# Second layer's attention by single heads instead of pairs, with 32x32 transposes on VectorE and the product in two chunks

## Chip, cores and metric

One NeuronCore of a Trainium2 chip runs the whole program. The metric is the device time of one execution in microseconds; the median of three runs of the kernel before is 4250.5 us (4236.22 to 4250.78).

## What is computed

The reference is a two-layer network on x of 4 batches x 1024 tokens x 128 features. Each layer normalizes, runs an attention, normalizes again and runs a second block (experts in the first layer, local attention with an MLP in the second). The part that the change touches is the second layer's attention, 16 heads of 64 features, cut to its core:

```python
q = (x @ Wq).reshape(b, s, 16, 64); k, v likewise        # b = 4, s = 1024
scores = 0.125 * einsum('bqhd,bkhd->bhqk', q, k)
scores = scores - 50.0 * triu(ones((s, s)), k=1)          # a penalty, later keys are not cut off
attn = softmax(scores, axis=-1)
out = einsum('bhqk,bkhd->bqhd', attn, v).reshape(b, s, 1024)
return out @ Wr                                           # then x = x + ga * this
```

Since later keys are only penalized, all 1024 x 1024 scores of each of the 64 heads (4 batches x 16) are needed.

## The kernel before, in words

`program` calls the stages one after the other; each is a block of five instruction streams (TensorE `pe`, VectorE `dve`, ScalarE `act`, GpSimd `pool`, SyncE `sp`) that wait for each other by semaphores, and a stage begins when the one before has ended on all engines. PSUM has eight banks of 512 fp32 columns by 128 partitions.

`attention(nc, g, 1)` works by pairs of heads. A pair is two jobs (`TILES_OF`), each with four of the eight query tiles of 128 rows, for both heads, so a job has eight units `s` of 128 queries x 1024 keys. There are 64 jobs, `turns` runs `turn(J)` for J from 0 to 65, and in turn J the engines do the scores of job J and the transposes and products of job J - 1. The order is written out by hand: within unit `s` TensorE issues

- the scores of the unit (L1136): the queries and keys are split into a high and a low part of type fp32r, stacked in 128 rows (64 high, 64 low). Two matmuls, one with the stack and one with its halves exchanged (`q_turned`), give the sum of all four part products, for each of two banks: four matmuls of 128x128 by 512 columns;
- the transposes of one key tile of job J - 1 (L1147), eight 128x128 through the identity, into banks 4 and 5;
- the product with v of that key tile (L1163), the two heads side by side in the two column halves of the array (`tile_position=(0, row)`), fp32, each matmul as two instructions;
- sometimes an item in bank 7: projections of q, k and v of the next pair (L1090, L1094), the reciprocal sums turned to rows (L1108), or the output projection (L1115).

VectorE takes the row minimum of the scores (queries carry a factor -0.125): the columns before the diagonal tile by one reduction (L1210), the others with `causal_rows` added (L1225). It copies one head's transposes to SBUF (L1233), computes the low parts (L1189), scales the product (L1276) and adds the output to x (L1260). ScalarE computes exp(minimum - score) with the row sum (L1326), copies the other head's transposes (L1315), the high parts (L1294), v (L1300) and the sums (L1340). GpSimd exchanges the halves of the query stack (L1061) and gates the output weights (L1069). SP loads for each pair the tokens of its batch and its weights (L1003 to L1007).

Of the kernel before, what the change touches and what calls it, by code (L numbers as in the profile page):

```python
# [17 lines left out]
P = 128  # L18
# [6 lines left out]
PAIRS = BATCH * HEADS // 2  # L25
# [735 lines left out]
class Plan:  # L761

    JOBS = 2 * PAIRS
    TILES_OF = ((0, 3, 4, 7), (1, 2, 5, 6))
    ORDER = (3, 2, 1, 0)

    def __init__(self, layer):
        self.layer = layer
        self.causal = layer == 0
        self.rows = 32 if layer == 0 else 64
        self.group = 2 if layer == 0 else 1
        self.GROUPS = 8 // self.group  # L780
        self.prep = 0 if layer == 0 else 6
        self.total = 0
        self.index = {}
        for n in range(self.prep):
            self.index["prep", 0, n] = self.total
            self.total += 1
        for J in range(self.JOBS + 2):
            for s in range(8):
                for kind, job, n in self.items(J, s):
                    self.index[kind, job, n] = self.total  # L790
                    self.total += 1

    def steps(self, J):
        return self.TILES_OF[J % 2][-1] + 1 if self.causal else 8

    def step(self, J):

        return J // 2 * (self.steps(0) + self.steps(1)) + (J % 2) * self.steps(0)

    def width(self, J, i):  # L800
        return (self.TILES_OF[J % 2][i] + 1) * P if self.causal else SEQ

    def plain(self, J, i):

        tile = self.TILES_OF[J % 2][i]
        return max(0, tile - 1) * P if self.causal else tile * P

    def plains(self, J, u=0):

        if J < 0:  # L810
            return 0
        per = [sum(self.plain(j, self.ORDER[s // 2]) > 0 for s in range(8)) for j in range(2)]
        return J // 2 * sum(per) + (J % 2) * per[0] + sum(self.plain(J, self.ORDER[s // 2]) > 0 for s in range(u))

    def first(self, J, kt):

        return sum(tile < kt for tile in self.TILES_OF[J % 2]) * P if self.causal else 0

    def groups(self, J):

        return -(-self.steps(J) // self.group)

    def kts(self, J, m):

        return range(self.group * m, min(self.group * (m + 1), self.steps(J)))

    def product(self, J, s):

        if s % self.group:
            return None, None  # L830
        if s:
            return J - 1, s // self.group - 1
        return J - 2, self.groups(J - 2) - 1

    def items(self, J, s):

        out = []
        if s == 1 and 0 <= J - 2 < self.JOBS:
            out.append(("y", J - 2, 0))
        if s == 2 and 0 <= J - 1 < self.JOBS:  # L840
            out.append(("r", J - 1, 0))
        if self.prep and s in (3, 5, 7) and J < self.JOBS - 2:
            out.append(("prep", J // 2 + 1, 3 * (J % 2) + (s - 3) // 2))
        return out


def at(it, jj, f):

    if isinstance(it, int):
        return f(4 * it + jj)  # L850
    per = f(4 * 3 + jj) - f(4 * 2 + jj)
    return it * per + (f(4 * 2 + jj) - 2 * per)


def wait(eng, sem, it, jj, f):

    v = at(it, jj, f)
    if not isinstance(v, int) or v > 0:
        eng.wait_ge(sem, v)


def settle(eng, sem):

    eng.sem_inc(sem, 1)


def turns(eng, plan, turn):


    last = plan.JOBS // 4 - 1  # L870
    for jj in range(4):
        turn(0, jj, jj)
    with eng.Fori(1, last) as it:
        for jj in range(4):
            turn(it, jj, 8 + jj)
    for jj in range(6):
        turn(last, jj, 4 * last + jj)


def batch_of(it, jj):  # L880

    return (4 * it + jj) // 16 if isinstance(it, int) else (it * 4 + jj) // 16


def attention(nc, g, layer):
    plan = Plan(layer)
    tag = f"a{layer}_"
    rows = plan.rows
    SLOTS = 8
    LOADS = 16 * (2 * SLOTS + 4)  # L890
    JOBS = plan.JOBS
    stage_sems = []
    with ExitStack() as ctx:
        ctx.callback(give_back, nc, stage_sems)

        def sb(name, shape, dt=F32):
            return ctx.enter_context(nc.sbuf_tensor(tag + name, shape, dt))

        def sem(name):
            return kept(nc, stage_sems, tag + name)  # L900


        if layer == 0:
            q_stack = [[sb(f"q_stack{n}", [P, 2, SEQ], BF16)] for n in range(2)]
            toeplitz = [sb(f"toeplitz{n}", [P, 2, 2 * P]) for n in range(2)]
        else:

            q_stack = [[sb(f"q_stack{n}", [P, 2, SEQ], F32R), sb(f"q_turned{n}", [P, 2, SEQ], F32R)] for n in range(2)]
            causal_rows = sb("causal_rows", [P, SEQ])
            h_pair = sb("h_pair", [P, SEQ])  # L910
            w_qk = sb("w_qk", [P, 2, 2 * 64])
            w_q = sb("w_q", [P, 2 * 64])
            w_v = sb("w_v", [P, 2 * 64])
        k_stack = [sb(f"k_stack{n}", [P, 2, SEQ], F32R if layer else BF16) for n in range(2)]
        v = [sb(f"v{n}", [P, TB, 2, rows]) for n in range(2)]
        w_out_raw = [sb(f"w_out_raw{n}", [P, DIM]) for n in range(2)]
        w_out = [sb(f"w_out{n}", [P, DIM]) for n in range(2)]
        probs = [sb(f"probs{n}", [P, 2, 4, SEQ]) for n in range(2)]
        BUFFERS = 2 * plan.group
        turned = [[sb(f"turned{h}{n}", [P, BANK]) for n in range(BUFFERS)] for h in range(2)]  # L920
        plain_min = sb("plain_min", [P, 16])
        row_min = sb("row_min", [P, 16])
        row_sum = sb("row_sum", [P, 2, 8])
        inv_sum = sb("inv_sum", [P, 8])
        inv_wide = sb("inv_wide", [P, 4, 2, 64])
        inv_rows = sb("inv_rows", [P, BANK])
        out_T = [sb(f"out_T{n}", [P, BANK]) for n in range(2)]

        scores_bank = lambda s: g.ps[:, 2 * (s % 2):2 * (s % 2) + 2, :].rearrange("p a n -> p (a n)")
        turn_bank = [g.ps[:, 4, :], g.ps[:, 5, :]]  # L930
        out_bank = g.ps[:, 6, :]
        shared = g.ps[:, 7, :]

        scores_done = sem("scores_done")
        plain_done = sem("plain_done")
        min_done = sem("min_done")
        probs_done = sem("probs_done")
        turn_done = [sem(f"turn_done{h}") for h in range(2)]
        turned_out = [sem(f"turned_out{h}") for h in range(2)]
        product_done = sem("product_done")  # L940
        inv_done = sem("inv_done")
        wide_done = sem("wide_done")
        out_done = sem("out_done")
        item_done = sem("item_done")
        item_out = sem("item_out")
# [1551 lines left out]
```

## Time and profile before

| | us |
|---|---|
| median of three runs | 4250.5 (4236.22 to 4250.78) |
| profiled execution | 4225.78 |
| its span (first to last instruction) | 4223.8 |
| TensorE busy | 3724.4 (88%) |
| VectorE busy | 2953.0 (70%) |
| ScalarE busy | 2253.0 (53%) |
| GpSimd busy | 909.7 (22%) |

The profile is of one execution. Matmuls are pipelined, so their busy times overlap; the distance between two starts tells the pace. The second layer's attention is the stretch from 1178 to 3042 us. "Granted clock" is TensorE's clock as a share of 2.4 GHz; 0.50 is 1.2 GHz.

### The profile page before, as it was taken

Reading aid. Unit: us, or ns where it says so; the run is one execution under the profiler, and the core shown is the slowest. Engines: PE = TensorE matmul, PEld = TensorE weight load, DVE = VectorE, ACT = ScalarE, POOL = GpSimd, SP = SyncE. Lnnn points to the kernel's source line nnn. Section 1 sums busy time; section 2 is a strip of 40 time slices with the busy share of each in tenths; the row PEclk is TensorE's granted clock in tenths of the full one; section 3 lists DMA queues with packets and bytes.
Section 4 is the critical chain, followed back from the end, with each engine's and each line's share of the span. In section 5 each row is a group of like instructions: output and inputs, shape, how many; then the busy total and the mean of one; then the engine's idle time right before and its main releaser. Section 6 shows DMA issues by size and latency. Waiting matters only on the chain. (4 is left out here: it accounts for less than half of the span.)

```text
span 4223.8 us, 72356 instructions
## 1 busy us (share of the span) xinstructions
PE 3724.4 (88%) x22868; PEld 2437.8 (58%) x22868; DVE 2953.0 (70%) x7572; ACT 2253.0 (53%) x4575; POOL 909.7 (22%) x663
## 2 busy tenths in 40 slices
PE   6799999599969999999999999999858887588877
PEld 3455555388846666666666666666546663366652
DVE  4677776455657777777777777777668885588866
ACT  2355555333346666666666666666446663366643
POOL 0000000000010000000000000000058882388850
PEclk8799999699979999999999999999979999799988
DMA  3100000100000000000000000000000000000000
GB/s 132 51 22 19 22 24 9 36 0 0 0 23 8 16 15 15 15 15 15 7 15 15 15 15 15 15 7 15 1 23 1 1 0 5 23 2 1 0 6 20
DMA packets 44577, 67.57 MB, mean 16 GB/s; under 512 B 8323, under 2 KB 29963, under 8 KB 43724
## 3 DMA queue, kind: packets, MB, share of 16 engines
q1 hardware_dynamic: 44412, 65.54, 4.7%
q8 instruction: 83, 1.36, 0.1%
q14 instruction: 82, 0.67, 0.1%
HBM read 38.20 MB, written 10.53 MB: 12 GB/s over the span
## 5 line engine op out<-in xcount | busy, mean ns | idle before, releaser
L1326 ACT ACTIVATE a_probs<-ps,a_row_min 128x1024 f32<-128x1024 f32 x512 | 571.1, 1115 | 252.1 <-DVE a_row_min L1225 251.9
L1163 PE MATMUL ps<-a_turned,a_v 128*64 128x512 f32 x2048 | 552.1, 617 | 32.2 <-DVE a_out_T L1276 32.2
L1210 DVE TENSOR_REDUCE a_plain_min<-ps 128x1 f32<-128x896 f32 (+6 forms) x448 | 309.4, 691 | 345.8 <-PE ps L1136 330.3
L1315 ACT ACTIVATE a_turned<-ps 128x512 f32<-128x512 f32 x512 | 305.7, 597 | 447.8 <-PE ps L1147 447.0
L1147 PE MATMUL ps<-ident,a_probs 128*128 128x128 f32 x4096 | 530.4, 272 | 2.2 <-ACT a_probs L1326 1.1
L1147 PEld LDWEIGHTS ps<-ident,a_probs 128*128 128x128 f32 x4096 | 477.6, 141 | 76.3 <-DVE a_turned L1233 6.0
L1136 PE MATMUL ps<-a_k_stack,a_q_stack 128*128 128x512 f32 x1024 | 492.3, 481 | 3.5 <-ACT a_probs L1326 3.5
L731 ACT ACTIVATE a_probs_T<-ps 128x512 f32<-128x512 f32 x576 | 312.1, 595 | 251.3 <-PE ps L585 215.4
L1136 PE MATMUL ps<-a_k_stack,a_q_turned 128*128 128x512 f32 x1024 | 404.2, 395 | 0.0
L1225 DVE CUSTOM_DVE_ANT_0 ps<-ps,a_causal_rows,a_plain_min 128x128 f32<-128x128 f32 (+6 forms) x448 | 340.2, 759 | 86.2 <-DVE a_plain_min L1210 86.2
L1233 DVE COPY a_turned<-ps 128x512 f32<-128x512 f32 x512 | 351.5, 687 | 8.4 <-PE ps L1147 8.4
L673 DVE TENSOR_REDUCE a_maxima<-ps 128x1 f32<-128x512 f32 (+3 forms) x512 | 246.5, 503 | 124.2 <-PE ps L557 123.9
L1136 PEld LDWEIGHTS ps<-a_k_stack,a_q_stack 128*128 128x128 f32 x1024 | 194.1, 190 | 215.3 <-issue 187.1
L1061 POOL CAST a_q_turned<-a_q_stack 64x1024 fp32r<-64x1024 f32 x128 | 132.5, 1035 | 561.5 <-DVE a_q_stack L1189 550.8
L1929 ACT ACTIVATE t_probs<-ps,t_row_min 128x192 f32<-128x192 f32 x512 | 208.1, 419 | 72.5 <-DVE t_row_min L2020 68.7
L2020 DVE CUSTOM_DVE_ANT_0 ps<-ps,t_mask 128x192 f32<-128x192 f32 x512 | 167.4, 389 | 104.2 <-PE ps L1821 98.1
L1808 PE MATMUL ps<-t_w_part,t_h_part 128*128 128x512 f32 x612 | 170.3, 425 | 70.2 <-DVE t_h_part L1988 60.7
L1136 PEld LDWEIGHTS ps<-a_k_stack,a_q_turned 128*128 128x128 f32 x1024 | 194.6, 190 | 52.7 <-issue 30.1
L677 DVE CUSTOM_DVE_ANT_0 ps<-ps,near_by_query 128x256 f32<-128x256 f32 (+1 forms) x576 | 208.2, 396 | 20.4 <-PE ps L557 20.4
L557 PE MATMUL ps<-a_k_rows,a_q_rows 24*128 24x512 f32 (+3 forms) x768 | 188.6, 434 | 31.3 <-DVE a_maxima L673 15.5
L1765 POOL TENSOR_TENSOR t_probs<-t_probs,t_inv_sum 128x768 f32<-128x768 f32 x128 | 187.8, 1467 | 117.3 <-DVE t_inv_sum L2027 117.3
L1754 POOL TENSOR_TENSOR t_inv_norm<-t_squared_norm,t_minus_half 128x16 f32<-128x16 f32 x68 | 197.9, 2911 | 1.2 <-DVE t_squared_norm L2013 1.2
(234 smaller groups left out, 7034.1 us busy)
## 6 DMA issues: line engine op xcount, KB each, us to landing
a_h_pair<-hT SPq DMA_DIRECT2D x32, 512.0 KB, 3.1
qk_dram<-pj_part SPq DMA_DIRECT2D x16, 512.0 KB, 3.3
a_q_rows<-qk_dram SPq DMA_DIRECT2D x192, 32.0 KB
a_k_rows<-qk_dram SPq DMA_DIRECT2D x192, 32.0 KB
mirrored<-bias_dram SPq DMA_DIRECT2D x2, 2048.0 KB
a_w_qk<-in_w_qk SPq DMA_DIRECT2D x64, 64.0 KB, 2.5
e_w<-in_w SPq DMA_DIRECT2D x3, 1024.0 KB
x<-in_x_in SPq DMA_DIRECT2D x4, 512.0 KB, 5.8
```

The source lines that it names most:

```text
L673: last = dve.tensor_reduce(m[:, row, h:h + 1], bank[:, col:col + n], AX, ALU.max)
L677: last = dve.tensor_tensor_reduce(out=bank[:, col:col + n], in0=bank[:, col:col + n], in1=g.near_by_query[:, G % 4 * 4 + h, first:first + ...
L731: act.activation(probs_T[(q + s) % 2][:, h, :], key_bank(slot), ACT.Exp).then_inc(probs_done, 1)
L1136: mm = pe.matmul(scores_bank(s)[:, k0:k1], q[:, h, q0:q0 + P], k_stack[n][:, h, k0:k1], start=(m == 0), stop=(m == len(q_stack[n]) - 1))
L1147: mm = pe.transpose(turn_bank[h][:, i * P:(i + 1) * P], probs[(J - 1) % 2][:, h, i, s * P:(s + 1) * P], g.ident[:])
L1163: mm = pe.matmul(out_bank[row:row + rows, off:], v[job // 2 % 2][:, kt, h, :], turned[h][kt % BUFFERS][:, off:], start=(kt < plan.group), ...
L1210: dve.tensor_reduce(plain_min[:, slot:slot + 1], sc[:, 0:plain], AX, ALU.min)\
L1225: dve.tensor_tensor_reduce(out=sc[:, plain:width], in0=sc[:, plain:width], in1=add, scale=1.0, scalar=floor, op0=ALU.add, op1=ALU.min, acc ...
L1233: dve.tensor_copy(turned[0][s % BUFFERS][:, off:], turn_bank[0][:, off:]).then_inc(turned_out[0], 1)
L1315: act.activation(turned[1][s % BUFFERS][:, off:], turn_bank[1][:, off:], ACT.Copy)\
L1326: act.activation(probs[J % 2][:, h, i, 0:width], scores_bank(s)[:, 0:width], ACT.Exp, bias=row_min[:, slot:slot + 1], scale=-1.0, accum_ou ...
L1929: done = act.activation(probs[s][:, j, P - LWIN:], score_of(j), ACT.Exp, bias=row_min[:, s, j:j + 1], scale=-1.0, accum_out=row_sum[:, s, ...
```

## The change

`attention(nc, g, 1)` is replaced by a new function `attention1(nc, g)`, and `Plan`, `turns`, `at`, `wait` and `attention`, which nothing else uses, are removed. The new function works by single heads: job J of 64 is one head of one batch, with eight steps `w` of 128 queries x 1024 keys.

- Keys lie in 128 rows x 512 columns: keys 0 to 511 in rows 0 to 63, the others in rows 64 to 127. Queries lie twice, in both row halves. High and low parts are separate tiles. The scores are three part products (high-high, high-low, low-high) on two row tiles of 64 rows, each with its own bank; the penalty of 50 is added by matmuls with 0/1 tiles (`own_row`, `later`, `ones`, `fifty`).
- VectorE takes one minimum over both banks and transposes the exponentials in place in 32x32 blocks. GpSimd computes the low parts and scales and adds the output.
- The product has 16 steps of eight matmuls, on four row tiles times two column tiles of the array. After the block transposes, row tile a holds, for each block of 32 keys, the queries of block a of each tile; its sums go to bank 4 + a (256 columns: eight tiles x 32 queries). Column tile 0 takes the even blocks of keys, column tile 1 the odd ones, each for the 64 features; the output projection adds the two halves, as its weights stand in both. The product needs each 32 keys of v on all four row tiles, which SP makes by 16 copies a head in SBUF.
- A turn J has: scores of J at every step w; at w = 1 the wait for the taken-out product of J - 2 and the q projections of J + 1; at w = 2 those of k and v; at w = 3 the output projection of J - 2; at w = 4 and w = 6 eight steps each of the product of J - 1.

The core of the diff:

```diff
@@ program @@
-            attention(nc, g, 1)
+            attention1(nc, g)
@@ attention1, sync @@
+                def spread_values(J):
+                    sp.wait_ge(v_done, J + 1)
+                    if J >= 2:
+                        sp.wait_ge(product_done, J - 1)
+                    for a in range(4):
+                        for c in range(4):
+                            sp.dma_start(v_all[J % 2][32 * a:32 * a + 32, :, c, :], v_own[32 * c:32 * c + 32, :, :])\
+                                .then_inc(v_in[J % 2], 16)
...
@@ attention1, gpsimd @@
+                pool.tensor_scalar(w_q[:], w_q[:], -0.125, None, ALU.mult).then_inc(scaled, 1)
...
+                low(0)
+                for J in range(JOBS + 2):
+                    if job(J + 1):
+                        low(J + 1)
+                    if job(J - 1):
+                        gate_output(J - 1)
+                    if job(J - 2):
+                        pool.wait_ge(y_out, J - 1)
+                        pool.wait_ge(inv_done, J - 1)
+                        inv = inv_sum[:, J % 2].unsqueeze(2).to_broadcast([P, TB, DIM])
+                        pool.tensor_tensor(y_own[:], y_own[:], inv, ALU.mult).then_inc(y_scaled, 1)
+                        pool.wait_ge(y_scaled, J - 1)
+                        rows = g.x[:, (J - 2) // HEADS * TB:((J - 2) // HEADS + 1) * TB, :]
+                        pool.tensor_tensor(rows, rows, y_own[:], ALU.add).then_inc(y_added, 1)
@@ attention1, tensor @@
+                def scores(J, w):
+                    k = TB * J + w
+                    if w == 0:
+                        pe.wait_ge(lo_done, 3 * (J + 1))
+                    if k >= 2:
+                        pe.wait_ge(probs_done, k - 1)
+                    own, off = w // 4, w % 4 * P
+                    for m, (of_q, of_k) in enumerate(((0, 0), (0, 1), (1, 0))):
+                        for c, rows in enumerate(HALVES):
+                            mm = pe.matmul(score_bank(k, c), q_parts[J % 2][of_q][rows, w * P:(w + 1) * P],
+                                           k_parts[J % 2][of_k][rows, :], start=(m == 0), stop=(m == 2 and c < own),
+                                           tile_position=(64 * c, 0))
+                    for half in range(2):
+                        rows = HALVES[own]
+                        mm = pe.matmul(score_bank(k, own)[:, off:], own_row[rows, half], later[rows, half, 0:BANK - off], start=False,
+                                       stop=(half == 1), tile_position=(64 * own, 0))
+                        if half == 0 and own == 0:
+                            pe.matmul(score_bank(k, 1), ones[HALVES[1], :], fifty[HALVES[1], :], start=False, stop=True,
+                                      tile_position=(64, 0))
+                    mm.then_inc(scores_done, 1)
...
+                def product(J, steps):
+                    for s in steps:
+                        for c, cols in enumerate(HALVES):
+                            b = 2 * s + c
+                            for a in range(4):
+                                rows = slice(32 * a, 32 * a + 32)
+                                mm = pe.matmul(g.ps[cols, 4 + a, 0:8 * 32], v_all[J % 2][rows, b // 4, b % 4, :],
+                                               probs[J % 2][rows, :, 32 * b:32 * b + 32], start=(s == 0), stop=(s == STEPS - 1),
+                                               tile_position=(32 * a, 64 * c))
+                    if s == STEPS - 1:
+                        mm.then_inc(product_done, 1)
...
+                for J in range(JOBS + 2):
+                    for w in range(TB):
+                        if job(J):
+                            scores(J, w)
+                        if w == 1:
+                            if job(J - 2):
+                                pe.wait_ge(out_taken, J - 1)
...
+                            if job(J + 1):
+                                project(J + 1, 0)
+                                project(J + 1, 1)
+                        if w == 2 and job(J + 1):
+                            project(J + 1, 2)
+                            values(J + 1)
+                        if w == 3 and job(J - 2):
+                            if job(J + 1):
+                                pe.wait_ge(whole_done, 3 * (J + 1) + 2)
+                            output(J - 2)
+                        if w == 4 and job(J - 1):
+                            if job(J + 1):
+                                pe.wait_ge(whole_done, 3 * (J + 1) + 3)
+                                pe.wait_ge(v_done, J + 2)
+                            if job(J - 2):
+                                pe.wait_ge(y_out, J - 1)
+                            pe.wait_ge(turned, TB * J)
+                            pe.wait_ge(v_in[(J - 1) % 2], 256 * ((J - 1) // 2 + 1))
+                        if w in (4, 6) and job(J - 1):
+                            product(J - 1, range(4 * (w - 4), 4 * (w - 2)))
@@ attention1, vector @@
+                for k in range(JOBS * TB + 1):
+                    J, w = divmod(k, TB)
+                    if k < JOBS * TB:
+                        minimum(k)
+                    if k:
+                        turn(k - 1)
+                    if w == 0 and J:
...
+                        dve.reciprocal(inv_sum[:, (J - 1) % 2], row_sum[:, (J - 1) % 2]).then_inc(inv_done, 1)
@@ attention1, scalar @@
+                for J in range(JOBS + 2):
+                    for w in range(TB):
+                        if job(J):
+                            exps(J, w)
+                        if w == 0 and job(J - 2):
+                            take_out(J - 2)
+                        if w in (1, 2) and job(J + 1):
+                            split(J + 1, w - 1)
+                        if w == 3:
+                            if job(J + 1):
+                                split(J + 1, 2)
+                                values(J + 1)
+                            if job(J - 2):
+                                take_output(J - 2)
```

`minimum` is one `tensor_reduce` of 128x1024 in PSUM; `turn` one `dve.transpose` of 128x1024 in SBUF, in place; `exps` one exponential of 128x1024 with its sum; `split` two copies of 128x512 (the high part, rounded to fp32r, and the whole); `values` one copy of 128x512; `take_out` and `take_output` one copy of 128x1024 each. `project(J, 0)` and `(J, 1)` are one fp32 matmul of 512 columns each, `project(J, 2)` two in column tiles; `values` on TensorE is eight fp32 matmuls of 64 columns, `output` eight of 128.

## Rows read from the trace of the kernel before

**Rows 1.** Windows: length, busy us of each engine, granted clock, DMA share, GB/s
```profile
1178.00:1208.00 30.00, 12.12 (x25) 5.56 (x25) 5.51 (x8) 5.34 (x10) 7.12 (x8) 0.50 0.08 27
1208.00:3017.00 1809.00, 1769.39 (x9574) 1099.40 (x9573) 1313.27 (x2470) 1118.54 (x1899) 159.14 (x186) 1.00 0.04 14
```
**Rows 2.** One line, L1136: ns min/median/max, first and last start
```profile
L1136 PE MATMUL ps<-a_k_stack,a_q_stack x1024: 389/475/1415, 1207.9 to 3016.8; 128*128 128x512 f32 x171
```
**Rows 3.** Timeline of TensorE through one tile: start us, length us, engine, line
```profile
1988.43 0.50 PE L1136 MATMUL ps<-a_k_stack,a_q_stack 128*128 128x512 f32 x1
1988.77 0.39 PE L1136 MATMUL ps<-a_k_stack,a_q_turned 128*128 128x512 f32 x1
...
1989.46 1.03 PE L1147 MATMUL ps<-ident,a_probs 128*128 128x128 f32 x8
1990.43 1.08 PE L1163 MATMUL ps<-a_turned,a_v 128*64 128x512 f32 x4
1991.44 1.16 PE L1094 MATMUL ps<-a_w_v,a_h_pair 128*128 128x128 f32 x8
1992.35 0.47 PE L1136 MATMUL ps<-a_k_stack,a_q_stack 128*128 128x512 f32 x1
```
**Rows 4.** Timelines of other stages: four column tiles, then two row tiles
```profile
502.93 1.04 PE L630 MATMUL ps<-a_probs_T,v_ones 128*9 128x512 f32 x8
...
3300.30 0.92 PE L1821 MATMUL ps<-t_k_ring,t_q_T 64*128 64x192 f32 x8 [0.46 <-ACT t_probs L1929]
```
**Rows 5.** Groups of VectorE by form (busy us, mean ns), then its timeline
```profile
L1210 DVE TENSOR_REDUCE a_plain_min<-ps 128x1 f32<-128x896 f32 x64 | 69.9, 1092 | 62.8 <-PE ps L1136 62.8
L1210 DVE TENSOR_REDUCE a_plain_min<-ps 128x1 f32<-128x512 f32 x64 | 44.2, 691 | 39.5 <-PE ps L1136 38.3
L1244 DVE COPY a_inv_wide<-a_inv_sum 128x512 f32<-128x512 f32 x64 | 27.3, 426 | 2.2
...
L2008 DVE TENSOR_REDUCE t_squared_norm<-t_squares 128x16 f32<-128x1024 f32 x25 | 30.1, 1206 | 0.0
...
3300.90 0.69 DVE L1997 TENSOR_TENSOR t_by_cos<-ps,t_rot 128x512 f32<-128x512 f32 x1
3301.51 0.75 DVE L2000 TENSOR_TENSOR t_by_sin<-ps,t_rot 128x256 f32<-128x256 f32 x2
```
**Rows 6.** Timelines of VectorE and ScalarE
```profile
1992.12 0.14 DVE L1225 DVE_READ_ACCUMULATOR2_ANT a_row_min<- 128x1 f32 x1
...
1992.30 1.12 ACT L1326 ACTIVATE a_probs<-ps,a_row_min 128x1024 f32<-128x1024 f32 x1 [1.16 <-DVE a_row_min L1225]
1993.31 0.19 ACT L1326 ACTIVATION_READ_ACCUMULATOR a_probs<-ps,a_row_min 128x1 f32 x1
1993.40 0.58 ACT L1300 ACTIVATE a_v<-ps 128x512 f32<-128x512 f32 x1
...
3305.16 0.39 ACT L1941 ACTIVATE t_out_T<-ps 128x256 f32<-128x256 f32 x1
3305.43 0.62 ACT L1937 ACTIVATE t_probs_T<-ps 128x512 f32<-128x512 f32 x1
```
**Rows 7.** Groups of GpSimd by form: busy us, mean ns, idle before
```profile
L1746 POOL TENSOR_TENSOR t_rotated<-t_by_cos,t_by_sin 128x1024 f32<-128x1024 f32 x68 | 160.3, 2357 | 53.1 <-DVE t_by_sin L2000 48.1 <-PE ps L1869 5.0
```
**Rows 8.** DMA issues (KB each, us to landing), then SP's timeline in the first attention
```profile
a_h_pair<-hT SPq DMA_DIRECT2D x32, 512.0 KB, 3.1
...
159.71 3.98 SPq L526 DMA_DIRECT2D a_q_rows<-qk_dram  x12
```
**Rows 9.** Timeline at the stage's end: last tile's scores, last operation
```profile
3016.19 0.50 PE L1136 MATMUL ps<-a_k_stack,a_q_stack 128*128 128x512 f32 x1
...
3040.98 0.69 DVE L1260 TENSOR_TENSOR x<-x,ps 128x512 f32<-128x512 f32 x1 [1.27 <-PE ps L1115]
```
**Rows 10.** Windows in the first attention and in local attention, columns as rows 1
```profile
250.00:750.00 500.00, 477.30 (x3824) 281.57 (x3824) 360.51 (x1451) 292.42 (x543) 0.00 (x0) 0.96 0.06 19
3200.00:3500.00 300.00, 254.66 (x2207) 200.12 (x2205) 261.19 (x797) 184.33 (x623) 253.28 (x149) 1.00 0.00 1
```

More of the change, by code:

```diff
@@ L758, in _ @@
                             take_out(G - 1, 0)
[L761 to L844, printed above, removed]
@@ L847, in at @@
[L847 to L859, printed above, removed]
 def settle(eng, sem):
     eng.sem_inc(sem, 1)
[L867 to L877, printed above, removed]
@@ L880, in batch_of, with attention1 @@
[L880 to L891, printed above, removed]
+def attention1(nc, g):
+    JOBS = BATCH * HEADS
+    BLOCKS = SEQ // 32
+    STEPS = BLOCKS // 2
+    HD = DIM // 2
     stage_sems = []
@@ L896, in sb @@
         def sb(name, shape, dt=F32):
-            return ctx.enter_context(nc.sbuf_tensor(tag + name, shape, dt))
+            return ctx.enter_context(nc.sbuf_tensor("a1_" + name, shape, dt))
         def sem(name):
[L900 to L913, printed above, removed]
@@ L922, in attention @@
[L922 to L932, printed above, removed]
@@ L934, in attention @@
[L934 to L945, printed above, removed]
@@ new lines, in attention1 @@
+        whole = [sb(f"whole{n}", [P, BANK]) for n in range(2)]
+        v_own = sb("v_own", [P, TB, HD])
+        v_all = [sb(f"v_all{n}", [P, TB, 4, HD]) for n in range(2)]
+        probs = [sb(f"probs{n}", [P, TB, SEQ]) for n in range(2)]
+        own_row = sb("own_row", [P, 2, P], F32R)
+        later = sb("later", [P, 2, BANK], F32R)
+        ones = sb("ones", [P, P], F32R)
+        fifty = sb("fifty", [P, BANK], F32R)
+        row_min = sb("row_min", [P, 2 * TB])
+        row_sum = sb("row_sum", [P, 2, TB])
@@ new lines, in values, with output @@
+                def values(J):
+                    head, tok = J % HEADS, J // HEADS * SEQ
+                    for t in range(TB):
+                        mm = pe.matmul(item_bank(3)[:, t * HD:(t + 1) * HD], g.hT[:, tok + t * P:tok + (t + 1) * P], w_v[:, head, :],
+                                       start=True, stop=True)
+                    mm.then_inc(v_mm, 1)
+                def output(J):
+                    pe.wait_ge(w_out_done, J + 1)
+                    for t in range(TB):
+                        mm = pe.matmul(item_bank(t // 4)[:, t % 4 * P:(t % 4 + 1) * P], out_T[:, t * P:(t + 1) * P], w_out[J % 2][:],
+                                       start=True, stop=True)
+                    mm.then_inc(y_mm, 1)
@@ L1279, in _, with minimum @@
-                if layer == 0:
-                    dve.memset(out_T[0][:], 0.0)
-                for n in range(min(4, plan.prep)):
-                    split(0, 0, None, ("prep", 0, n))
-                turns(dve, plan, turn)
+                def minimum(k):
+                    dve.wait_ge(scores_done, k + 1)
+                    slot = k % (2 * TB)
+                    two = g.ps[:, 2 * (k % 2):2 * (k % 2) + 2, :].rearrange("p c n -> p (c n)")
+                    dve.tensor_reduce(row_min[:, slot:slot + 1], two, AX, ALU.min).then_inc(min_done, 1)
@@ new lines, in _ @@
+                for n in range(3):
+                    split(0, n)
+                values(0)
+                for J in range(JOBS + 2):
[12 more added lines that the diff above has]
+                                take_output(J - 2)
```

460 lines of the change are left out of this document (120 added, 340 removed).

## The prediction

> **What bounds the kernel now.** I read the windows first, to place the stage. The second layer's attention runs from 1178 to 3042 us, 1863 of 4224 us, and the change touches nothing else. In its steady part TensorE is busy for 1769 of 1809 us at the full clock, 1.00 (2.4 GHz), while VectorE has 1313 and ScalarE 1119 us [rows 1]. The view of one line gives the pace: scores start from 1207.9 to 3016.8 us for 512 row tiles, so 3.54 us a tile, 28.3 us a head [rows 2]. Then the timeline of TensorE through one tile [rows 3]: first score matmul at 1988.43, second 0.34 later (0.11 of it the first weight load), then one every 0.23 us; eight transposes from 1989.46; the product in two column tiles from 1990.43, 1.01 us for two rounds of 512 columns; a preparation item, eight matmuls in 0.91. Nothing is waited for. TensorE is the bound, and another engine's relief would be worth nothing.
>
> **What TensorE does after.** The transposes (0.97 us a tile) go to VectorE, and the product, 1.01 us a step and so 8.1 us a head, becomes 16 steps of eight matmuls over 32 rows and 256 columns. I price a round from the shown ones. A 512-column fp32 instruction takes 0.43 us [rows 3], so a 256-column one takes 0.213. Four column tiles run beside each other (eight 512-column instructions in 1.04 us, in series 3.4), and so do two row tiles (eight 192-column ones in 0.92 us, in series 1.3 and the tail) [rows 4]. Row and column tiles at once are in no row. Bounds: all eight at once, 0.213 a round; or the two column tiles of a row group in turn, 0.427. I take 0.213, as each kind alone is at full rate. A chunk is 16 rounds, 3.42, and 0.15 for first load and drain (1.01 less two times 0.43, rows 3): **3.57 us**.
>
> Scores become three matmuls on two row tiles, 3 x 0.23 = 0.69, and a mask of two matmuls of 512 down to 128 columns: 0.46, 0.35, 0.24 and 0.22 us. With 0.11 for the first load and 0.09 for the drain where the tiling changes, a tile takes 1.02 to 1.35 us; eight make 9.2 us, against 8 x 1.03 before. Projections of q (two of 2 x 0.43, plus 0.20) take 1.91, that of k 1.00; values and output are each 16 instructions at 0.11 (eight in 0.91, rows 3), 1.94 with ends. Sum: 9.2 + 7.1 + 1.9 + 1.0 + 1.9 + 1.9 = **23.1 us a head against 28.3**. Were TensorE still full, this would save 5.2 x 64 = 330 us. It will not be.
>
> **The other engines.** VectorE: the minimum over 1024 columns has no row; 896 cost 1092 ns and 512 cost 691, 1.04 ns a column, so 1.23 us. Successive operations overlap by 0.08 (0.69 us long, the next 0.61 later), so it occupies 1.14 [rows 5]. The 32x32 transpose of 128x1024 in SBUF is in no row. Below: two elements a column-time, as the 426 ns SBUF copy of 512 has it, 0.85. Above: two passes, 2.4. I take **1.21**, the 1024-element SBUF reduction, the nearest row in size and memory [rows 5]; it occupies 1.13. That is 18.3 us a head. The Trainium skill (VectorE: DVE Perf Modes, The three transpose paths) gives 311 ns for 128x128 bf16 on this engine; an estimate from it with 1.04 ns a column would be 1.24 us, and the sum 2 us longer.
>
> ScalarE: an exponential occupies 1.10 us and its sum is out at 1.20. Two 512 copies occupy 0.98 (0.62 long, overlapping by 0.13 like the 256-column one, 0.39 long and 0.26 to the next), a 1024 copy ends after 1.02 and occupies 0.89 (0.39 for 256 columns and some 0.8 ns each further) [rows 6]. A head: 8.8 + 2.9 + 0.5 + 1.8 = 14.0 us. GpSimd: two 1024-column operations of up to 2.36 [rows 7], three subtractions of half that width, about 1.2 each, and a 128-column one: 9 us, on no path. SP: 16 copies a head; issues cost 0.33 each (12 in 3.98), a 512 KB copy lands in 3.1 us [rows 8]. Some 10 us, wanted a head later: nothing, while a head lasts over 20 us. The 16 copies are also waited for by ScalarE's next copy of values, again a head later.
>
> **Where the waits go.** No engine is full, so the period is the longest loop through the in-order queues. TensorE waits at step 1 for ScalarE's taking out of the product, at step 4 for ScalarE's taking out of the output projection before a chunk may start, and scores always for the exponential two tiles back. VectorE takes minimum k, then transpose k-1. I follow one head from the end of the output copy (time 0), hand-off 0.04 to 0.06 (minimum out 1992.26, exponential 1992.30, rows 6):
> - hand-off and semaphores 0.15, chunk 3.57, scores 5 (1.15) and 6 (1.03), chunk 3.57: 9.47. Scores 7 to their last column out: 1.16. At 10.6 VectorE has finished transpose 5 (about 9.7).
> - minimum 7 (1.14), transpose 6 (1.13), minimum 0 of the next head (1.23): 14.13. Exponential 0 (1.10 + 0.05), product taken out (1.02): 16.3.
> - q projections after their wait (1.97), scores 2 (1.14), k and values (2.94), scores 3 out (1.16): 23.5.
> - minimum 3 (1.28), exponential 3 (1.10), q/k split (0.98), values (0.49), output copy (1.02): **28.4 us**.
>
> TensorE works 23.1 of these and idles some 5.3, near 12.2, 14.4 and 27 us of the loop; VectorE 18.3. What TensorE saves is spent waiting. The loop is as long as the present period, 28.3.
>
> **Ends.** Before, first operation to first scores takes 29 us, half of it serial round trips at clock 0.50 [rows 1]; after, about 20: 9.5 for 2 MB of weights (by the 512 KB row of rows 8 and the present start; 6 to 15), 2.1 for scaling 2048 columns, 8 for projections, splits and subtractions. Heads 0 and 1 lack products and take-outs: 11 us less. Behind the last tile's scores: now 3016.2 to 3041.7, 25.5 us [rows 9]; after 21 (minimum, exponential, transpose 4.9, both chunks 7.1, copies and output 4, GpSimd 4.7). Sum: 20 + 64 x 28.4 - 11 - 1 + 21 = 1846 against 1863: **-17 us**. The profiled execution, 4225.8 us (span 4223.8), would become 4209. It lies 25 under the median of the runs, 4250.5, so I forecast 4250.5 - 17 = **4234 us**, no change. About 0.5%, 21 us, is what a measurement here can tell from none, and 0.33 us a head is that much. The loop has some twenty terms; an error of 1 us in it is 64 us in the time, so its own range is 4170 to 4300.
>
> **Rivals.**
> - *The transposes take two passes, 2.4 us.* VectorE then holds 8 x 3.5 = 28 us a head. Followed in the same order, the loop gives 30.9 us: +2.5 x 64 = +160 us, **4395**. It decides from about 1.7 us a transpose, where transpose 5 ends after scores 7 are out. For it: no row has the operation. Against: every 4-byte row of this engine runs at 1.04 ns a column or better [rows 5]. Slower side.
> - *The eight tiles don't all run beside each other.* A round then takes over 0.213 us. At half more the loop grows by 3.4 us, +219: **4453**; with the column tiles in turn +438, 4672. Each 10% costs 44 us. For it: no row has both kinds at once. Against: each kind is at full rate alone [rows 4]. The Trainium skill (TensorE: Matmul & The Clock Gate, Part 3, Measured speedup vs the span model) tells of 3.07 times with four row tiles and 10.6 with sixteen, so less than the tile count; an estimate from it is a round 1.3 to 1.5 times as long.
> - *TensorE's clock falls.* It will be busy for 81%, in bursts. One stretch with 95% busy had 0.96, part of it at the lower level of 1.2 GHz; another with 85% busy had 1.00 [rows 10]. At 0.96 the 17 us of TensorE in the loop grow by 8%, 1.4 us: +87, **4320**. The stretch most like the new stage, the second, speaks against.
> - *Faster: the transposes run at the copy's rate,* 0.85 us. The loop holds one transpose: -0.36 x 64 = -23, **4211**. Against it, a copy isn't a transposition.
> - *The loop breaks.* If TensorE found the two take-outs done, the saving would be up to 330 us. The waits stand in the code and the order is fixed; I give it almost nothing.
>
> **Chances.** The loop as summed has 0.77: of its spread 0.35 ends faster by over 0.5%, 0.21 within, 0.21 slower. Two passes 0.07, tiles not together 0.06, clock 0.04, copy rate 0.06. Faster 0.41, within 0.5% 0.21, slower 0.38. The range goes down to 4150 and up to 4430, which takes in the two-pass case and half of the tiles'; some 0.15 is left out.
>
> **What would show it.** Right: heads 28.4 us apart in the scores' starts; TensorE busy for about 23 of them, waiting at step 1 and before the first chunk for ScalarE; chunks of 3.6 us; transposes of 1.2 us; a granted clock of 1.00; the copies of values never waited for. Wrong: VectorE without idle time (two passes), chunks over 4 us (tiles), clock below 0.97, or scores waiting for a queue that I gave nothing, SP's or GpSimd's.

## The result and the profile after

The changed kernel takes 4467.25 us (median of 4 runs, 4454.19 to 4482.78), the kernel before 4250.64 beside it: ratio 1.0519, interval 1.0477 to 1.0562. It is **5% slower**. The forecast was 4234 us, no change, with a range from 4150 to 4430. The profiled execution took 4472.24 us (span 4470.5). The stage grew from 1887 to 2101 us, taken from the start of the normalization before it to the start of the one behind it: +214 us, and the medians differ by 216.6. (The clock in the first attention, which is the same code, is not the same in every profile, so the stage begins at 1208 us here and at 1178 before.)

The page: busy time of the engines, and the granted clock in 40 slices.

```profile
PE 3668.2 (82%) x36436; PEld 2551.9 (57%) x36436; DVE 2820.8 (63%) x6164; ACT 2077.3 (46%) x4255; POOL 1295.5 (29%) x868
...
PEclk8699888699888888988888888888869998899989
```

No engine is full, as forecast. But through the whole stage, where before the clock was 1.00 [rows 1], the clock line shows 8 and 9. The windows say where. Columns as in rows 1; first the start of the stage, its steady part and its end, then one head cut into six stretches:

```profile
1208.00:1232.00 24.00, 7.75 (x24) 3.49 (x24) 0.00 (x0) 3.56 (x7) 14.98 (x18) 0.54 0.37 91
1232.00:3258.00 2026.00, 1691.86 (x22980) 1200.83 (x22982) 1194.24 (x1084) 945.57 (x1589) 527.89 (x378) 0.89 0.16 37
3258.00:3286.00 28.00, 15.64 (x296) 12.33 (x292) 3.70 (x4) 5.19 (x6) 8.62 (x6) 0.79 0.00 1
...
2001.80:2003.50 1.70, 0.00 (x0) 0.00 (x0) 1.67 (x2) 1.70 (x4) 1.49 (x2) 1.00 0.00 0
2003.50:2008.90 5.40, 5.35 (x130) 4.60 (x130) 0.70 (x1) 0.93 (x2) 4.40 (x3) 0.68 0.05 15
2008.90:2019.60 10.70, 9.12 (x177) 6.93 (x170) 8.37 (x8) 3.75 (x7) 0.00 (x0) 1.00 0.15 33
2019.60:2021.60 2.00, 0.09 (x1) 0.00 (x0) 2.00 (x4) 1.99 (x3) 0.00 (x0) 1.00 0.44 101
2021.60:2025.20 3.60, 3.56 (x4) 1.08 (x4) 1.22 (x2) 2.29 (x4) 0.38 (x1) 0.53 0.45 104
2025.20:2033.80 8.60, 8.60 (x63) 6.50 (x62) 4.75 (x4) 4.17 (x8) 2.18 (x2) 1.00 0.08 17
```

TensorE stands still for 1.70 us, and in the stretch behind it the mean clock is 0.68; it stands still for 2.00 us, and behind that the clock is 0.53, so almost wholly at 1.2 GHz. In the other stretches of the head it is 1.00. TensorE's own timeline of the same head (the part in brackets is the wait ahead of the row and who ended it):

```profile
2003.55 5.40 PE L956 MATMUL ps<-a_probs,a_v_all 32*64 32x256 f32 x128 [1.76 <-issue]
2008.88 1.19 PE L912 MATMUL ps<-a_k_part,a_q_part 64*128 64x512 f32 x7
...
2011.06 3.71 PE L956 MATMUL ps<-a_probs,a_v_all 32*64 32x256 f32 x128
2014.70 1.19 PE L912 MATMUL ps<-a_k_part,a_q_part 64*128 64x512 f32 x7
...
2018.38 0.96 PE L912 MATMUL ps<-a_k_part,a_q_part 64*128 64x512 f32 x6 [1.57 <-ACT a_probs L1032]
...
2021.64 3.68 PE L928 MATMUL ps<-hT,a_w_q 128*128 128x512 f32 x4 [1.95 <-ACT a_out_T L1053]
2025.25 0.97 PE L912 MATMUL ps<-a_k_part,a_q_part 64*128 64x512 f32 x6
...
2035.61 0.73 PE L956 MATMUL ps<-a_probs,a_v_all 32*64 32x256 f32 x8 [1.76 <-issue]
```

Two chunks with the same 128 instructions take 5.40 and 3.71 us, and the four instructions of the q projections 3.68. The next head's first chunk starts 32.06 us later. ScalarE's timeline shows that both of these waits are among the three forecast: the product taken out (L1053, done at 2021.58, the projections start at 2021.64) and the output projection taken out (L1060, done at 2035.40, the chunk starts at 2035.61; the trace calls that one "issue"). The third, 1.57 us ahead of the scores of step 1, is for the exponential, and the clock is 1.00 behind it.

```profile
2020.57 1.01 ACT L1053 ACTIVATE a_out_T<-ps 128x1024 f32<-128x1024 f32 x1
...
2034.35 1.05 ACT L1060 ACTIVATE a_y_own<-ps 128x1024 f32<-128x1024 f32 x1
```

The groups of the new operations: busy us, mean ns, idle before.

```profile
L1009 DVE STREAM_TRANSPOSE a_probs<-a_probs 128x1024 f32<-128x1024 f32 x512 | 630.5, 1232 | 0.3
L1004 DVE TENSOR_REDUCE a_row_min<-ps 128x1 f32<-128x1024 f32 x512 | 618.3, 1208 | 859.4 <-PE ps L917 859.4
...
L1047 ACT ACTIVATE a_v_own<-ps 128x512 f32<-128x512 f32 x64 | 38.9, 607 | 1.0 <-PE ps L939 1.0
L871 POOL TENSOR_SCALAR a_w_q<-a_w_q 128x2048 f32<-128x2048 f32 x1 | 5.4, 5372 | 4.4 <-DMA a_w_v<-in_w_v 4.4
```

Over the 48 heads from the 10th on, the q projections start 32.0 us apart (28.4 forecast). The first chunk takes on the mean 4.59 us from its first matmul's start to its last one's, the second 3.33; the two q projections take 2.64 between these starts, and 1.39 in a kernel shown below whose TensorE keeps its clock there. That is 2.5 of the 3.6 us by which a head is too long; the rest lies in what follows while the clock is still low, as the scores of step 2 behind the projections.

### The profile page after: what moved, and what is told of

Its sections match the earlier page's. It is cut to its first block and busy times, and to the rows that moved or that the text cites. A ratio compares the mean times of both kernels' runs of the same rounds, so it can differ in the third digit from the quotient of the medians.

```text
span 4470.5 us, 92776 instructions
## 1 busy us (share of the span) xinstructions
PE 3668.2 (82%) x36436; PEld 2551.9 (57%) x36436; DVE 2820.8 (63%) x6164; ACT 2077.3 (46%) x4255; POOL 1295.5 (29%) x868
## 5 line engine op out<-in xcount | busy, mean ns | idle before, releaser
L1004 DVE TENSOR_REDUCE a_row_min<-ps 128x1 f32<-128x1024 f32 x512 | 618.3, 1208 | 859.4 <-PE ps L917 859.4
L956 PE MATMUL ps<-a_probs,a_v_all 32*64 32x256 f32 x16384 | 556.3, 425 | 112.2 <-issue 107.3
L1009 DVE STREAM_TRANSPOSE a_probs<-a_probs 128x1024 f32<-128x1024 f32 x512 | 630.5, 1232 | 0.3
L912 PE MATMUL ps<-a_k_part,a_q_part 64*128 64x512 f32 x3072 | 517.5, 433 | 104.5 <-ACT a_probs L1032 102.1
L956 PEld LDWEIGHTS ps<-a_probs,a_v_all 32*64 32x64 f32 x16384 | 445.2, 149 | 201.4 <-issue 132.4
L912 PEld LDWEIGHTS ps<-a_k_part,a_q_part 64*128 64x128 f32 x3072 | 306.4, 193 | 317.3 <-issue 138.9
L928 PE MATMUL ps<-hT,a_w_q 128*128 128x512 f32 x256 | 232.4, 1062 | 136.7 <-ACT a_out_T L1053 119.0
L917 PE MATMUL ps<-a_later,a_own_row 64*128 64x512 f32 (+3 forms) x1024 | 243.8, 319 | 0.0
L917 PEld LDWEIGHTS ps<-a_later,a_own_row 64*128 64x128 f32 x1024 | 196.9, 192 | 35.2
L584 PE MATMUL ps<-near_by_key,ident_r 128*128 128x256 f32 (+1 forms) x1152 | 198.2, 312 | 0.0
```

Of the source, the lines that this page charges most:

```text
L584: mm = pe.matmul(key_bank(slot)[:, col:col + width], g.ident_r[:], g.near_by_key[part][:, q % 4 * 4 + h, first:first + width], start=False ...
L912: mm = pe.matmul(score_bank(k, c), q_parts[J % 2][of_q][rows, w * P:(w + 1) * P], k_parts[J % 2][of_k][rows, :], start=(m == 0), stop=(m = ...
L917: mm = pe.matmul(score_bank(k, own)[:, off:], own_row[rows, half], later[rows, half, 0:BANK - off], start=False, stop=(half == 1), tile_po ...
L928: mm = pe.matmul(item_bank(n), w_q[:, head].rearrange("p c d -> p (c d)"), g.hT[:, tok + n * BANK:tok + (n + 1) * BANK], start=True, stop= ...
L956: mm = pe.matmul(g.ps[cols, 4 + a, 0:8 * 32], v_all[J % 2][rows, b // 4, b % 4, :], probs[J % 2][rows, :, 32 * b:32 * b + 32], start=(s == ...
L1004: dve.tensor_reduce(row_min[:, slot:slot + 1], two, AX, ALU.min).then_inc(min_done, 1)
```

## The experiments

Each is the changed kernel with the edit shown. The kernel before, run beside them on the same chip, had medians of 4233.0 us (beside the first four experiments), 4250.1 (the next four) and 4246.3 (the last two), and 4250.6 beside the change itself; where rows of different groups are compared, the ratios are the fairer measure. One measure is used throughout, from the trace: the share of the time of those 48 heads in which the granted clock is at its lower level of 1.2 GHz. Work done at half the clock takes twice as long, so half of the low time is lost, as far as TensorE works in it and is on the path; the last column is the head less half of its low time.

| kernel | median us | ratio to before (interval) | us a head | share at 1.2 GHz | less half of it |
|---|---|---|---|---|---|
| the change | 4467.25 | 1.0519 (1.0477-1.0562) | 32.0 | 0.227 | 28.4 |
| matmuls in both waits | 4320.65 | 1.0190 (1.0155-1.0224) | 29.8 | 0.084 | 28.5 |
| matmuls in one wait | 4364.74 | 1.0330 (1.0273-1.0387) | 30.5 | 0.147 | 28.3 |
| four chunks | 4369.03 | 1.0312 (1.0283-1.0340) | 30.7 | 0.167 | 28.2 |
| take-out earlier | 4167.14 | 0.9846 (0.9812-0.9879) | 27.3 | 0.047 | 26.6 |
| k and v items earlier | 4294.21 | 1.0110 (1.0069-1.0151) | 29.4 | 0.188 | 26.7 |
| both earlier | 4055.49 | 0.9540 (0.9506-0.9573) | 25.55 | 0.014 | 25.4 |
| both, four chunks | 4211.36 | 0.9897 (0.9863-0.9932) | 28.3 | 0.133 | 26.4 |
| both, extra matmuls | 4086.12 | 0.9611 (0.9570-0.9651) | 26.1 | 0.019 | 25.9 |
| both, four, second buffer | 3974.44 | 0.9377 (0.9343-0.9412) | 24.3 | 0.000 | 24.3 |
| both, second buffer | 4044.45 | 0.9529 (0.9496-0.9562) | 25.5 | 0.025 | 25.2 |

### Is it the clock? Work added where TensorE waits

```diff
+                            if job(J - 2) and job(J):
+                                pe.wait_ge(probs_done, TB * J + 1)
+                                for n in range(2):
+                                    pe.matmul(g.ps[:, 0, 0:256], g.ident[:], g.hT[:, 0:256], start=True, stop=True)
...
+                        if w == 4 and job(J):
+                            pe.wait_ge(probs_done, TB * J + 4)
+                            for n in range(3):
+                                pe.matmul(g.ps[:, 2, 0:256], g.ident[:], g.hT[:, 0:256], start=True, stop=True)
```

The first part stands ahead of the wait of step 1, the second ahead of that of step 4; the second kernel has only the second part. The products are never read: the next scores of that bank overwrite them.

> The changed kernel with extra matmuls whose results nobody reads, in TensorE's two waits: two fp32 matmuls of 256 columns at step 1 behind exponential 0, three at step 4 ahead of the first chunk. They add 0.9 + 1.3 us of TensorE work a head and remove no wait. Theory A (the lower clock behind the two waits costs the 3.6 us by which a head is longer than the summed loop): granted clock of the stage from 0.89 to 0.97 or more, first chunk from 5.0 to 3.4 us, heads from 32.0 to 28.5-30 us apart, time 4240 to 4340 us. Theory B (the loop itself is longer than summed, and the clock falls only because TensorE waits): the clock may rise, the heads stay 32 us apart or more, 4467 us or above.

> The changed kernel with the extra matmuls at step 4 only. Theory A: the first chunk goes from 5.0 to 3.4 us (-1.5 us a head, about -95 us, 4370 us), while the q projections behind the step 1 wait stay at 3.6 us instead of 1.9. Theory B: 4467 us or above.

Measured: 4320.65 us, **147 less with more work done** (3.1% by the ratios), and 4364.74, 103 less with the second part alone. Window of the middle of the stage, and the first chunk and the q projections in TensorE's timeline, of the kernel with both:

```profile
1500.00:2500.00 1000.00, 902.33 (x12645) 662.57 (x12644) 629.30 (x573) 496.68 (x837) 284.23 (x202) 0.96 0.17 39
```

```profile
2006.90 3.71 PE L956 MATMUL ps<-a_probs,a_v_all 32*64 32x256 f32 x128 [0.27 <-issue]
...
2022.41 2.07 PE L975 MATMUL ps<-hT,ident 128*128 128x256 f32 x4 [1.03 <-ACT a_probs L1040]
2024.27 3.62 PE L928 MATMUL ps<-hT,a_w_q 128*128 128x512 f32 x4
```

The first chunk is now as short as the second, 3.71 us, in every one of the 48 heads (3.34 between first and last start, for 4.59). The wait at step 1 is filled only in part: 1.03 us of it is left ahead of the added matmuls, and in this head they run slow themselves and the projections stay at 3.62; over the heads these take 1.89 against 2.64. So the stage is at 0.96, not at 1.00. Any theory in which the tiles, the instruction count or a port make the chunk slow fails here, since nothing in the chunk has changed. The last column of the table says the same: with the low level taken off, the three kernels have the same loop, 28.3 to 28.5 us. The kernel with both parts shows it without that arithmetic too: in 19 of its 48 heads (cut at the second chunk) the clock never falls, and these are 28.7 us long. So the column comes out up to 0.3 us low; in the change, 0.4 us of each head's low time lies in waits, where it costs nothing.

### Is it the order of the chunks?

```diff
-                        if w in (4, 6) and job(J - 1):
-                            product(J - 1, range(4 * (w - 4), 4 * (w - 2)))
+                        if w >= 4 and job(J - 1):
+                            product(J - 1, range(4 * (w - 4), 4 * (w - 3)))
```

> The changed kernel with the product in four chunks of four steps, at w = 4, 5, 6 and 7. If the two chunks of eight are what makes the loop long, about 2 us a head come back (-130 us). By the summed loop only 0.4 us a head do (the minimum of tile 5 comes earlier, everything up to the next minimum 0 is VectorE's or TensorE's work in either order): -25 us, 4440 us, with the clock still at 0.89.

Measured: 4369.03 us, 98 less than the change (2.0% by the ratios), and neither of the two figures set down: the summed loop gave 4440 at an unchanged clock, the order of the chunks as the cause 130 us less than the change, 4337. The share at the lower level fell from 0.227 to 0.167, and less half of it a head is 28.2 us against 28.4: of the 1.3 us a head, 1.1 are clock again and 0.2 a shorter loop. The wait at step 1 is longer here (2.52 us on the mean for 1.95), and all of 33 such waits between 1500 and 2500 us have the low clock behind them, but only 16 of the 33 before the first chunk. The split of the product alone hardly helps the loop.

### Shortening the waits instead of filling them

One edit takes the product out in the turn that makes it (ScalarE, step 6 in place of step 0 of the next turn). The other splits k and copies v at step 2 in place of step 3, so that the output projection can be taken out right behind the exponential of step 3. The third kernel has both.

```diff
-                        if w == 0 and job(J - 2):
-                            take_out(J - 2)
+                        if w == 6 and job(J - 1):
+                            take_out(J - 1)
```

```diff
-                        if w == 3:
-                            if job(J + 1):
-                                split(J + 1, 2)
-                                values(J + 1)
-                            if job(J - 2):
-                                take_output(J - 2)
+                        if w == 2 and job(J + 1):
+                            split(J + 1, 2)
+                            values(J + 1)
+                        if w == 3 and job(J - 2):
+                            take_output(J - 2)
```

> The changed kernel with ScalarE taking out the product of a head at step 6 of the same turn, where it idles, instead of at step 0 of the next but one position. The step 1 wait of TensorE goes. By the loop alone: -1.1 us a head and the wait for exponential 0, -70 us. By theory A the clock no longer falls behind step 1: q projections 1.9 instead of 3.6 us, scores 2 1.1 instead of 2.0, so -3.5 us a head in all, -225 us, 4240 us, clock 0.93 or more.

> The changed kernel with ScalarE splitting k and copying v (1.5 us) at step 2, ahead of exponential 3, instead of behind it. By the loop alone -1.5 us a head (-95 us). By theory A (lower clock behind long waits) also the wait ahead of the first chunk shrinks from 2.2 to under 1 us, the chunk is no longer at 5.0 us, so -3 us a head: about 4270 us, with the q projections still slow behind the step 1 wait.

> Both moves of ScalarE's work. The summed loop becomes 24.9 us a head, TensorE 23.1 of it. Theory A: clock 0.98 to 1.00 in the stage, heads 25 to 25.5 us apart, time 4010 to 4060 us, faster than both kernels. If something else bounds the loop (VectorE's in-order pair of minimum and transpose counted too short), 26 to 27 us a head, 4080 to 4140 us.

Measured: 4167.14, 4294.21 and 4055.49 us; by theory A 4240, 4270 and 4010 to 4060 were set down, so the earlier take-out gained 73 us more than that, the earlier items 24 less, and both together are within it. TensorE's timeline with the earlier take-out:

```profile
2013.16 0.96 PE L912 MATMUL ps<-a_k_part,a_q_part 64*128 64x512 f32 x6 [1.58 <-ACT a_probs L1032]
2014.40 1.98 PE L928 MATMUL ps<-hT,a_w_q 128*128 128x512 f32 x4
...
2026.67 3.71 PE L956 MATMUL ps<-a_probs,a_v_all 32*64 32x256 f32 x128 [1.76 <-issue]
```

The wait at step 1 is gone and the projections take 1.98 us. The wait before the chunk is as long as ever, 1.76 us, yet this chunk runs at the full clock: between 1500 and 2500 us the low level comes with 15 of 37 such waits, where it came with 24 of 31 in the change. So a wait of this size does not bring the low level each time, and what stands around it seems to count: this is where the gain beyond the sum lies. The heads without low time, 29 of 48, are 26.7 us long. Of the 4.7 us a head saved, 1.7 are loop and 3.0 clock. The other edit takes 1.7 us from the loop too, and most of the wait before the chunk with it (0.30 us are left on the mean, and the chunk takes 3.34); the wait at step 1 stays, 1.94 us, with the low clock behind all 34 of them, so that the clock is 0.91 in the same window, and the kernel is still 1.1% slower than the one before. Both together give 25.55 us a head at a clock of 0.99:

```profile
1500.00:2500.00 1000.00, 919.27 (x14231) 681.83 (x14228) 731.19 (x666) 586.76 (x985) 332.15 (x236) 0.99 0.20 46
```

This is 4.6% faster than the kernel before, with the same instructions as the change.

### A control, and a new wait

Two more kernels go on from both edits: one adds two unread matmuls at step 4, as above; one has four chunks, with the take-out at step 7.

> Both moves and two extra fp32 matmuls of 256 columns whose results nobody reads at step 4 (0.9 us of TensorE a head). If both moves already leave the clock at 1.00, this only costs, up to +0.9 us a head (+55 us); if the clock is still at 0.97 or lower with them, it costs nothing or gains up to 1 us a head.

> Both moves and four chunks of four steps (the product is taken out at step 7). With the waits gone, the chunks decide how long VectorE waits for scores. By the loop four chunks let minimum 5 start 1.7 us earlier, but add two changes of tiling (0.2 us each): 24.5 to 25 us a head, within 1% of the same with two chunks.

The control measured 4086.12 us, 31 more: where the clock is nearly full (0.99), such matmuls only cost. The four chunks measured 4211.36 us, 4% more than two, and so missed what was set down. ScalarE's copy of the values says why. In the change ScalarE hardly waits ahead of it (1.0 us of idle time in 64 copies, above), and with both edits and two chunks for 25.1 us in all. SP's issues, then ScalarE's copy:

```profile
2028.69 10.93 SPq L847 DMA_DIRECT2D a_v_all<-a_v_own  x16
...
2041.23 0.60 ACT L1047 ACTIVATE a_v_own<-ps 128x512 f32<-128x512 f32 x1 [2.29 <-DMA a_v_all<-a_v_own]
```

The product now ends a step later, SP may start its 16 copies (0.68 us each) only then, and `v_own`, a single buffer, is free 11 us later. ScalarE waits for it 147.4 us in 62 heads; behind it stand the exponential of step 3 and the take-out of the output projection, and TensorE's wait before the first chunk is 2.79 us on the mean, with the low clock behind 28 of 36. The next two kernels give `v_own` a second buffer.

```diff
-        v_own = sb("v_own", [P, TB, HD])
+        v_own = [sb(f"v_own{n}", [P, TB, HD]) for n in range(2)]
...
-                    if J:
-                        act.wait_ge(v_in[(J - 1) % 2], 256 * ((J - 1) // 2 + 1))
+                    if J >= 2:
+                        act.wait_ge(v_in[J % 2], 256 * (J // 2))
```

> Both moves and four chunks as before, and a second buffer for the values of a head, so that ScalarE's copy of them needn't wait for SP's 16 copies of the head before. Theory C (in the four-chunk version the product ends a step later, SP's copies, some 11 us, start later, and ScalarE's copy of values waits for them 2.4 us a head, 147 us in all): that wait is gone, heads 25.5 to 26 us apart instead of 28.33, the clock in the stage back at 0.98 or more, some 4055 to 4090 us. Rival D (four chunks cost by themselves, as VectorE and ScalarE idle between chunks): heads stay 28 us apart, 4190 to 4215 us.

> Both moves with two chunks, and the second buffer. There ScalarE waited for SP's copies in 34 of 64 heads, 25 us in all. Theory C: at most those 25 us, 4030 to 4055 us. Rival D: within 0.2% of the version without the buffer, 4050 to 4062 us, as other waits (of TensorE for exponentials) take the place.

With four chunks: **3974.44 us, 6.2% faster than the kernel before**. This rules out rival D, and it is 81 us below even the range of theory C. With two chunks 4044.45, within what theory C set down; its ratio and that without the buffer (0.9529 and 0.9540) have intervals that overlap, so no gain is shown there. With the buffer, four chunks beat two by 70 us (0.9377 against 0.9529, intervals apart), so the order of the chunks does count once nothing else holds the loop. Window and timeline of the first:

```profile
1220.00:2750.00 1530.00, 1506.42 (x22721) 1072.99 (x22722) 1190.68 (x1075) 931.61 (x1575) 527.06 (x375) 1.00 0.21 48
```

```profile
2009.81 1.98 PE L928 MATMUL ps<-hT,a_w_q 128*128 128x512 f32 x4
...
2017.75 0.63 ACT L1047 ACTIVATE a_v_own<-ps 128x512 f32<-128x512 f32 x1
...
2020.62 1.99 PE L956 MATMUL ps<-a_probs,a_v_all 32*64 32x256 f32 x64 [0.26 <-issue]
```

TensorE is busy for 1506 of 1530 us at 1.00, and between 1500 and 2500 us it has no wait over 0.3. The loop has become shorter than TensorE's own work, which is the bound again, at 24.3 us a head against 28.3 before. The wait for the copies was worth more than its 2.4 us a head, as the head went from 28.3 to 24.3: some 2.1 are loop and 1.9 the low clock behind TensorE's wait, which went with it.

## Why the prediction was wrong

**The step that failed** is the rival "TensorE's clock falls", with the 1.00 that the loop took for granted. I gave it 0.04 and +87 us, because of two stretches of the trace [rows 10], one of them called "most like the new stage". What they have in common with it is a busy share. Neither has what the loop itself forecast, three waits of 1.6 to 2 us a head: between 250 and 750 us the trace of before has one wait of TensorE over 0.7 us, between 3200 and 3500 none. What the runs showed in its place is the lower level with every wait of 1.95 us and with 24 of 31 waits of 1.76 us. The price was too small as well: a mean of 0.96 where 0.89 was measured, and 17 us of work, where the low level comes at the waits, on the path. Its sum has a slip the other way: 17 us of work at a mean of 0.96 take 4% longer, not 8%, so 0.7 us a head and +45, and even at 0.89 such a spread gives only some 2.1 us. The measured cost is 0.227 x 32.0 / 2 = 3.6 us a head, and 28.4 + 3.6 = 32.0 (or, by the heads whose clock never fell, 28.7 + 3.3).

The trace of before had a warning, in the very stretch at 0.96. Between 250 and 750 us TensorE has 13 groups of three waits of 0.42 to 0.56 us, 2.8 us apart, and each of the nine low stretches there begins in the third wait of such a group or up to 2.4 us behind it. One group, and what follows it (columns as in rows 1):

```profile
488.00:494.20 6.20, 4.72 (x34) 1.41 (x33) 5.61 (x10) 4.96 (x10) 0.00 (x0) 1.00 0.00 1
494.20:501.00 6.80, 6.80 (x28) 3.84 (x28) 3.66 (x15) 2.35 (x5) 0.00 (x0) 0.50 0.14 41
```

So the low level came with waits there too, and the forecast had longer ones. It is no rule, as four of the groups have none behind them, and as between 3200 and 3500 us there are waits of 0.4 to 0.7 us all along, at 1.00.

The Trainium skill (TensorE: Matmul & The Clock Gate, HAM oscillation — how this bites in real kernels) puts the cost of such a clock at half of the time spent throttled; the last column of the table agrees, to 0.3 us a head. The same page (A second HAM failure mode: psum-queue depth-cycling) of the Trainium skill tells of short pauses between groups of matmuls that make the clock go back and forth; this trace agrees, with waits of 1.76 and 1.95 us.

**The steps that held.** The work of TensorE: in the change it is busy 26.7 us a head, less 3.6 for the clock 23.1, as summed. Eight tiles beside each other: in a second chunk the eight matmuls of a round start within 0.05 us and the rounds 0.216 us apart, for 0.213, and from its start to the next scores it is 3.64 us, for 3.57. The rival of tiles in turn is out, and with it the estimate of 1.3 to 1.5 times as long a round; here measurement and the figures of the Trainium skill (TensorE: Matmul & The Clock Gate, Part 3, Measured speedup vs the span model) part, as a steady stream of rounds reached the whole eightfold (0.216 us for eight, where one alone would take 0.213 by rows 3). The minimum took 1.208 us, for 1.23, and the transpose 1.232, for 1.21; two passes and the copy's rate are both out (that row is 0.83 ns a column, which is not the two elements a column-time that the prediction calls it). The estimate of 1.24 from the Trainium skill (VectorE: DVE Perf Modes, The three transpose paths) was the nearer one. The waits are the three forecast, 1.58, 1.95 and 1.76 us on the mean, together 5.3, as summed. That the loop at a full clock is near the 28.4 us summed is shown by the first three kernels of the table, which have the same loop and three different clocks: 28.3 to 28.5 us by the last column, 28.7 where the clock never fell.

**Terms that were mis-sized.** The start, from the first load to the first scores, took 24.3 us for 20, as the scaling of 2048 columns on GpSimd took 5.37 us, not 2.1. From the last tile's scores to the end it took 27.3 us for 21: the last product, 9.07 us for 7.1, stands behind the output projection of head 62 (3.79 us, where the last one takes 2.05) and its copy (1.02), both left out of the sum. Together +10 us. SP's issues cost 0.65 us each, for 0.33; in the change that stays hidden, and in the four-chunk version with one buffer the wait for them stood on the path.

**The sum again:** -17 + 62 x 3.6 + 10 = +216 us, for the stage's +214 and 216.6 between the medians.

## What to carry to other kernels

Where a change turns a full TensorE into one that waits several times a period, price its clock at the waits, not by the mean of a stretch that is as busy: here two waits of 1.8 and 1.95 us a head brought 3.6 more, and a third of 1.6 nothing. A few matmuls that nobody reads, put into the wait, tell in one run whether the clock is the cause; the remedy is to move the other engines' copies forward until the wait is gone. When a loop has been shortened, look at each single buffer again, as a wait that was covered (here 11 us of DMA issues) comes up next and brings the clock down with it.

## Not expected of the hardware

- The clock fell to 1.2 GHz at waits as short as 1.8 to 2.0 us, in a stage whose TensorE is busy for 1692 of 2026 us: with all 31 waits of 1.95 us and 24 of 31 of 1.76 between 1500 and 2500 us (from 1.1 us before the wait's end to 1.2 behind it), and with none of 32 of 1.58. It is not a matter of length alone: with the other wait gone, those of 1.76 had it in 15 of 37. With the added matmuls in it, what is left of the wait at step 1, 1.03 us, still had it in 22 of 34. And in the kernels with both edits and two chunks, those of 1.58 had it within 1.8 us behind them in 3, 6 and 8 of 39 (as they are, with extra matmuls, with the second buffer).
- Adding work made the program 3.1% faster by the ratios (4467 to 4321 us).
- Eight tiles of 32 x 64 in fp32 run wholly beside each other; the 128x1024 fp32 transpose in 32x32 blocks, in place in SBUF, takes 1.232 us, nearly what the reduction of the same size takes from PSUM.
- Left open: what decides whether a wait brings the low level. In the first attention the low level came with 9 of 13 groups of three waits of some 0.5 us, and in 300 us of local attention with none of the waits of that size. The number of low stretches is not the same in every profile either. No run here tells why.
